# Row maxima of causal attention from four of nine split products, two heads at a time in separate row groups of TensorE

## The chip, the core and the metric

The kernel runs on one core of a Trainium2 chip. The metric is device time in microseconds (us) of one execution, the median of several runs. Engines are called by the names of the profile: PE (TensorE, matmul), PEld (its weight loads), DVE (VectorE), ACT (ScalarE), POOL (GpSimd), SP (the queue that issues most DMAs).

## The reference

One transformer layer on 8 batches of 512 tokens with 128 features, all in fp32:

- six modulation vectors per batch from `silu(c) @ wmod`; layernorm of `x`, scaled and shifted by two of them;
- causal attention with 16 heads of 8 features: `q = h Wq'`, `k = h Wk' / sqrt(8)`, `v = h Wv'`, softmax of `q k'` under the causal mask, times `v`; layernorm of the result, times `Wo`, gated, added to `x`;
- a second modulated layernorm; a router picks 2 of 8 experts per token by `sigmoid(h conf_w' + conf_b) * wealth`, softmax over the two bids, and each expert computes `down(silu(gate h) * up h)` with 512 hidden features; the weighted sum is gated and added to `x`.

The softmax needs a shift per row, so that no exponential overflows. Any shift near the row's maximum gives the same result up to rounding, since numerator and denominator carry the same factor.

## The kernel before, in words

The work has two stages. Attention (with the router of earlier batches woven in) takes 32 steps, one for each batch `b` and group `g` of four heads. Then the tokens, sorted by expert in DRAM, go through 71 tiles of 128 rows. The second stage is not touched by the change.

Each of q and k (fp32) is split into three bf16 parts whose sum is the fp32 value. The parts go to DRAM (`q_out`, `k_out`) and come back stacked (`stacks_in`, L376): for one head, 72 rows, which are 8 features x 9 pairs of parts. One bf16 matmul over these 72 rows gives a score block with fp32 accuracy.

For each step, TensorE does three things with the stacks, for three different steps at once:

- `nat` (L466), for the step two ahead: scores with the queries on the partitions, to find each row's maximum. There are 16 blocks (4 heads x 4 blocks of 128 queries, 512, 384, 256 or 128 keys wide), in 11 units (`nat_blocks`, L51). Each block is a 72-row matmul (L474) and a mask added on the diagonal by a 128-column matmul of an identity (L476). A unit fills one of four PSUM banks of `psN`. DVE reduces it in one pass (`maxima`, L1036) to negated maxima, and frees the bank; unit k waits until the unit that held its bank before, normally k-4, is reduced.
- `scores` (L488), for this step: the same products with the keys on the partitions, 10 units in two banks of `psT`. Two more rows of the stacks (74 in all) hold the negated maxima, so that the shift is part of the matmul. The maxima get there by `max_high`, `max_low` (DVE), `turn_max` (a transposition on PE, L519, into 32 columns), `keep_max` (ACT) and a DMA (`max_rows`, SP, L386). ACT takes the exponentials (L815) and POOL clears what lies above the diagonal (L1461).
- `values` (L505), fp32, for this step and the one before: exponentials times `vaug`, the values of four heads with a column of ones. Each head's weights have 32 columns (8 values, the one, 23 zeros), so that the four heads lie in four separate groups of 32 columns of the array, and fill all 128 partitions of `psO`.

The order on every engine is written out by hand: a step has 11 slots `k` (L593 for PE, DVE's and ACT's `step` likewise), and in each slot PE does `nat` unit k, `scores` unit k, and then what else is due: values behind slots 1, 3, 5 and 9; `turn_values` (L513) in slot 2 (3 for g = 2), `turn_max` in slot 4 (5 for g = 2); the projections of the next batches in slots 6, 7 and 10; the router's transposition in slot 8 (L566) and expert scores in slot 10 (L575, one row of weights, and L578) for g = 0. DVE does, in slot k, `maxima` unit k and pieces of the router's chain (`route`), of layernorms and of splits. Each engine works strictly in its own order, and waits on semaphores: `st_in` (stacks landed), `m_in` (max rows landed), `nat_full` and `nat_done` (a bank filled, reduced), `exp_done`, `masked`.

SP's order in a step (L389): it waits until the scores of the step before are done, issues the two stack loads for the step three ahead, then waits for this step's max rows and issues them, then the parts of the next batch. `nat` of a step needs its stacks one step after they were asked for.

Steps 0 to 6 and the last five are written out; those between run in loops on every engine.

## Time and profile before

| | |
|---|---|
| median of 3 runs | 778.65 us (768.03 to 780.59) |
| profiled execution | 773.41 us, span of the core 771.6 us |
| mean granted TensorE clock over the span | 0.908 |
| attention steps | 51.95 to 452.7 us of the span |
| busy: PE, DVE, ACT, POOL | 84%, 65%, 44%, 41% of the span |

A row of the trace names the engine, the line of the kernel, what is written and read, and the shapes; `x8` says that eight instructions are merged into one row. In square brackets stands how long the engine was idle before, and what ended that. A matmul's duration includes its way through the array, so the next one starts before it ends: the pace is read from starts.

### The profile page before, as it was taken

What the parts mean: (1) busy time and instruction counts of PE and PEld (TensorE: products, weight loads), DVE (VectorE), ACT (ScalarE), POOL (GpSimd) and SP (SyncE); (2) the same over time, 40 slices, a digit from 0 to 9 for tenths busy, and PEclk for the clock granted to TensorE, in tenths of its full rate; (3) what the DMA queues carried; (4) which work ended last, traced back from release to release, by engine and by line L of the source; (5) the groups of instructions that cost most, each with busy time, mean ns of one, the idle gap of its engine ahead of it and who ended that gap; (6) DMA issues with size and microseconds to landing.
All of it is one profiled execution on the core that took longest, in us unless ns stands there. A gap on an engine that the chain in (4) does not pass through costs nothing.

```text
span 771.6 us, 17044 instructions
## 1 busy us (share of the span) xinstructions
PE 647.6 (84%) x4319; PEld 369.6 (48%) x4320; DVE 498.2 (65%) x1608; ACT 340.9 (44%) x669; POOL 317.2 (41%) x443
## 2 busy tenths in 40 slices
PE   4789998997998989989989964159999999999920
PEld 1344444454454444544535424036666666666610
DVE  4898773986786876866867725525655566666536
ACT  1136673764665664655647742013333333333300
POOL 4105241536545455464565473703333333333334
PEclk9999996999997997998989985569999999999975
DMA  5707574252431422421421000311111111111156
GB/s 143 237 10 239 173 222 129 80 169 60 132 90 54 167 60 76 154 67 54 157 80 40 9 21 1 97 44 43 43 41 41 41 41 45 45 42 42 29 151 189
DMA packets 71140, 68.65 MB, mean 89 GB/s; under 512 B 8530, under 2 KB 64210, under 8 KB 71106
## 3 DMA queue, kind: packets, MB, share of 16 engines
q1 hardware_dynamic: 66786, 59.26, 26.7%
q0 software_dynamic: 4320, 8.99, 3.7%
q8 instruction: 16, 0.26, 0.1%
q14 instruction: 18, 0.15, 0.1%
HBM read 36.92 MB, written 31.03 MB: 88 GB/s over the span
## 4 chain that ended last, share of the span: by engine, by line
PE 67%; DVE 11%; issue 7%; POOL 4%; ACT 4%; DMA 4%; another core or an unknown queue 1%; SPq 1%; DVEq 0%; POOLq 0%; ACTq 0%
PE psO L505 9%; PE psO L726 8%; PE psN L707 8%; PE psT L488 8%; PE psN L708 8%; PE psN L474 8%; PE psT L716 4%; PE psN L476 3%; POOL dispatched L1496 2%; DVE negm L1036 2%; PE psM L513 2%; ACT probs L815 1%; PE psM L531 1%; DMA kst_all<-k_parts_dram 1%
## 5 line engine op out<-in xcount | busy, mean ns | idle before, releaser
L1036 DVE TENSOR_REDUCE negm<-psN 128x1 f32<-128x512 f32 (+3 forms) x352 | 216.4, 635 | 84.6 <-PE psN L476 74.1
L815 ACT ACTIVATE probs<-psT 128x512 f32<-128x512 f32 x320 | 184.0, 597 | 114.9 <-PE psT L488 96.2
L474 PE MATMUL psN<-kst_all,qst_all 72*128 72x256 bf16 (+3 forms) x512 | 149.7, 329 | 7.2 <-DMA kst_all<-k_parts_dram 4.9
L488 PE MATMUL psT<-qst_all,kst_all 74*128 74x384 bf16 (+3 forms) x512 | 129.8, 316 | 17.3 <-ACT probs L815 14.1
L1567 POOL DMA_INDIRECT expert_out<-kst_all,dest x71 | 68.5, 965 | 168.7 <-DVE kst_all L1376 164.3
L1461 POOL TENSOR_SCALAR_AFFINE_SELECT probs<-probs 128x512 f32<-128x512 f32 x128 | 80.5, 645 | 119.3 <-ACT probs L815 118.4
L924 ACT ACTIVATE probs<-psN 128x512 f32<-128x512 f32 x71 | 42.4, 597 | 169.1 <-PE psN L708 169.1
L476 PE MATMUL psN<-maskts,identb 128*128 128x128 bf16 x512 | 107.6, 235 | 0.0
L505 PE MATMUL psO<-probs,vaug 128*32 128x512 f32 (+3 forms) x1024 | 104.7, 484 | 0.8 <-POOL probs L1461 0.8
L1352 DVE TENSOR_TENSOR probs<-probs,psN 128x512 f32<-128x512 f32 x71 | 48.7, 686 | 83.0 <-ACT probs L924 81.9
L474 PEld LDWEIGHTS psN<-kst_all,qst_all 72*128 72x128 bf16 x512 | 53.1, 105 | 96.4 <-DVE negm L1036 48.4
L726 PE MATMUL psO<-down_w,probs 128*128 x568 | 75.2, 275 | 0.8 <-DVE kst_all L1376 0.6
L707 PE MATMUL psN<-gate_w,probs 128*128 x142 | 73.9, 602 | 1.2 <-issue 0.6
L708 PE MATMUL psN<-up_w,probs 128*128 x142 | 73.4, 599 | 0.0
L488 PEld LDWEIGHTS psT<-qst_all,kst_all 74*128 74x128 bf16 x512 | 42.9, 102 | 56.3 <-ACT probs L815 24.1
L726 PEld LDWEIGHTS psO<-down_w,probs 128*128 128x128 f32 x568 | 69.0, 192 | 1.3 <-issue 1.3
L1496 POOL DMA_INDIRECT dispatched<-rows,slots x56 | 55.3, 987 | 17.6 <-issue 15.2
L476 PEld LDWEIGHTS psN<-maskts,identb 128*128 128x128 bf16 x512 | 54.2, 106 | 10.5 <-issue 6.7
L716 PEld LDWEIGHTS psT<-identf,probs 128*128 128x128 f32 x284 | 35.5, 141 | 37.1 <-issue 36.5
L708 PEld LDWEIGHTS psN<-up_w,probs 128*128 128x128 f32 x142 | 27.3, 192 | 34.5 <-issue 34.5
L716 PE MATMUL psT<-identf,probs 128*128 128x128 f32 x284 | 42.7, 273 | 0.1
L931 ACT ACTIVATE probs<-psT 128x512 f32<-128x512 f32 x71 | 42.1, 593 | 1.0 <-PE psT L716 1.0
(213 smaller groups left out, 790.9 us busy)
## 6 DMA issues: line engine op xcount, KB each, us to landing
q_parts_dram<-qparts SPq DMA_DIRECT2D x24, 384.0 KB, 3.3
k_parts_dram<-kparts SPq DMA_DIRECT2D x24, 384.0 KB, 2.8
qst_all<-q_parts_dram SPq DMA_DIRECT2D x32, 288.0 KB
kst_all<-k_parts_dram SPq DMA_DIRECT2D x32, 288.0 KB
kst_all<-dispatched SPq DMA_DIRECT2D x71, 66.0 KB, 1.9
probs<-expert_out SPq DMA_DIRECT2D x16, 256.0 KB, 4.9
xall<-in_x SPq DMA_DIRECT2D x8, 256.0 KB, 4.2
gate_w<-in_gateT SPq DMA_DIRECT2D x4, 512.0 KB, 5.0
```

Source lines behind the costliest of these rows:

```text
L474: pe.matmul(psN[:, k % NBANKS, col:col + w], qst[g][0:KROWS, j, tb * P:(tb + 1) * P], kst[g][0:KROWS, j, 0:w], start=True, stop=False)
L476: mm = pe.matmul(psN[:, k % NBANKS, col + w - P:col + w], identb[:], maskts[:], start=False, stop=True)
L488: mm = pe.matmul(psT[:, u % TBANKS, col:col + S - P * blk], kst[g][0:KALL, j, blk * P:(blk + 1) * P], qst[g][0:KALL, j, blk * P:S], start= ...
L505: mm = pe.matmul(psO[32 * j:32 * j + 32, blk * P:S], vaug[:, blk, g * J + j, :], probs[:, g % 2, o:o + w], start=(c == 0), stop=(c == TB - 1))
L707: pe.matmul(psG[par], xgT[par], gate_w[:, bass.ds(e, 1), :], start=True, stop=True)
L708: pe.matmul(psU[par], xgT[par], up_w[:, bass.ds(e, 1), :], start=True, stop=True).then_inc(gu_full, 1)
L716: mm = pe.transpose(psH[:, c * P:(c + 1) * P], hh[par][:, c * P:(c + 1) * P], identf[:])
L726: mm = pe.matmul(psY, hhT[par][:, c * P:(c + 1) * P], down_w[:, bass.ds(e, 1), c, :], start=(c == 0), stop=(c == FC - 1))
L815: nc.scalar.activation(probs[:, g % 2, 512 * u:512 * (u + 1)], psT[:, u % TBANKS, :], ACT.Exp, scale=SOFTMAX_SCALE).then_inc(exp_done, 1)
L1036: nc.vector.tensor_reduce(dst, src, axis=AX.X, op=ALU.max, negate=True).then_inc(nat_done, 1)
L1461: gp.affine_select(out=v, in_=v, compare_op=ALU.is_ge, fill=0.0, base=0, pattern=[[0, J], [1, P]], channel_multiplier=-1).then_inc(masked, 1)
L1496: gp.indirect_dma_start(xd[:, :], bass.IndirectOffsetOnAxis(ap=slots_of(b)[:, k, n:n + 1], axis=0), rows_of(b)[:, n, :], None).then_inc(di ...
```

## The change

- `nat` reads new tiles: `qnat`, `knat`, two of each, with 32 rows per head (8 features x the first four of the nine pairs of parts) at partitions 0, 32, 64 and 96. They are loaded by SP with two DMAs per step (`nats_in`), ahead of the stacks, for the step three ahead.
- A unit of `nat` is now two heads with the same query block: two 32-row matmuls into two banks, then two masks. There are 8 units per step, in slots 0, 1, 2, 4, 5, 6, 7 and 8 (`NAT_AT`); they use two pairs of banks, and unit k waits until unit k-2 is reduced. DVE takes the maxima of both heads in one pass over both banks.
- The stacks are now waited for by `scores`, no longer by `nat`.
- `vaug` has 9 columns per head instead of 32. The rest of `psO` is cleared once at the start by DVE, and PE waits for that; POOL no longer clears `vaug`.
- At the start SP issues the loads for steps 0 and 1 first, those for steps 2 and 3 after `nat` of steps 0 and 1.

```diff
-NAT = 11
+NPARTS = 4
+NAT = 2 * TB
+NAT_AT = {0: 0, 1: 1, 2: 2, 4: 3, 5: 4, 6: 5, 7: 6, 8: 7}
...
+SLOTS = 11
+NPAIRS = NBANKS // 2
...
+def nat_block(k):
+    tb = TB - 1 - k // 2
+    return tb, 2 * (k % 2), P * (tb + 1)
...
-        vaug = sb("vaug", [P, TB, H, 32])
+        vaug = sb("vaug", [P, TB, H, D + 1])
...
+            def nats_in(b, g):
+                for dst, src in ((qnat[g % 2], qd), (knat[g % 2], kd)):
+                    sp.dma_start(dst[:], src[bass.ds(b * E + g * J * D, J * D)]
+                                 .rearrange("r a b t -> r (a b) t")[:, 0:NPARTS]).then_inc(nt_in[g], 16)
...
                     hold("sp", sp, t_full, UNITS * (4 * b + g))
+                    nats_in(*step_at(b, g, 3))
                     stacks_in(*step_at(b, g, 3))
...
             hold("sp", sp, qk_out, 96)
+            nats_in(0, 0)
+            nats_in(0, 1)
             for g in range(G):
                 sp.wait_ge(consts_ready, g + 1)
                 stacks_in(0, g)
+            sp.wait_ge(nat_full, NAT)
+            nats_in(0, 2)
             max_rows(0, 0)
+            sp.wait_ge(nat_full, 2 * NAT)
+            nats_in(0, 3)
...
             def nat(b, g, k):
                 if k == 0:
-                    pe.wait_ge(st_in[g], 32 * (b + 1))
-                ago = freed_by(k, NAT, NBANKS)
-                if not (isinstance(b, int) and NAT * (4 * b + g) + k < ago):
-                    pe.wait_ge(nat_done, NAT * (4 * b + g) + k + 1 - ago)
-                for col, j, tb, w in nat_blocks(k):
-                    pe.matmul(psN[:, k % NBANKS, col:col + w], qst[g][0:KROWS, j, tb * P:(tb + 1) * P],
-                              kst[g][0:KROWS, j, 0:w], start=True, stop=False)
-                    mm = pe.matmul(psN[:, k % NBANKS, col + w - P:col + w], identb[:], maskts[:],
-                                   start=False, stop=True)
+                    pe.wait_ge(nt_in[g], 32 * (b + 1))
+                if not (isinstance(b, int) and NAT * (4 * b + g) + k < NPAIRS):
+                    pe.wait_ge(nat_done, NAT * (4 * b + g) + k + 1 - NPAIRS)
+                tb, j0, w = nat_block(k)
+                for i in range(2):
+                    o = 32 * (j0 + i)
+                    pe.matmul(psN[:, 2 * (k % 2) + i, 0:w], qnat[g % 2][o:o + 32, tb * P:(tb + 1) * P],
+                              knat[g % 2][o:o + 32, 0:w], start=True, stop=False)
+                for i in range(2):
+                    mm = pe.matmul(psN[:, 2 * (k % 2) + i, w - P:w], identb[:], maskts[:], start=False, stop=True)
                 mm.then_inc(nat_full, 1)
 
             def scores(b, g, u):
                 if u == 0:
+                    pe.wait_ge(st_in[g], 32 * (b + 1))
                     pe.wait_ge(m_in[g], 16 * MPARTS * (b + 1))
...
-                    mm = pe.matmul(psO[32 * j:32 * j + 32, blk * P:S], vaug[:, blk, g * J + j, :],
+                    mm = pe.matmul(psO[32 * j:32 * j + D + 1, blk * P:S], vaug[:, blk, g * J + j, :],
                                    probs[:, g % 2, o:o + w], start=(c == 0), stop=(c == TB - 1))
...
-                for k in range(NAT):
-                    if there(b, g, 2):
-                        nat(*step_at(b, g, 2), k)
+                for k in range(SLOTS):
+                    if there(b, g, 2) and k in NAT_AT:
+                        nat(*step_at(b, g, 2), NAT_AT[k])
...
+            V.memset(psO[:], 0.0).then_inc(og_clear, 1)
...
-                dst = negm[:, g % 2, blocks[0][1]:blocks[-1][1] + 1, blocks[0][2]]
-                src = psN[:, k % NBANKS, 0:w * len(blocks)].rearrange("p (h s) -> p h s", s=w)
+                tb, j0, w = nat_block(k)
+                dst = negm[:, g % 2, j0:j0 + 2, tb]
+                src = psN[:, 2 * (k % 2):2 * (k % 2) + 2, 0:w]
                 nc.vector.tensor_reduce(dst, src, axis=AX.X, op=ALU.max, negate=True).then_inc(nat_done, 1)
...
-            gp.memset(vaug[:], 0.0).then_inc(vaug_set, 1)
-            hold("pool", pool, vaug_set, 1)
             gp.memset(vaug[:, :, :, D:D + 1], 1.0).then_inc(vaug_set, 1)
```

## Rows read from the trace of the kernel before

**Rows 1.** The page: busy time of each engine (share of the span), instructions.

```profile
PE 647.6 (84%) x4319; PEld 369.6 (48%) x4320; DVE 498.2 (65%) x1608; ACT 340.9 (44%) x669; POOL 317.2 (41%) x443
```

**Rows 2.** Windows, one step each: length, busy time by engine, clock, DMA share, GB/s.

```profile
72.70:83.17 10.47, 10.22 (x88) 4.86 (x87) 7.14 (x16) 6.67 (x14) 5.28 (x5) 1.00 0.63 168
119.36:135.50 16.14, 16.14 (x100) 8.27 (x98) 7.75 (x16) 7.24 (x13) 3.34 (x5) 0.62 0.39 105
252.14:264.96 12.82, 11.97 (x102) 6.54 (x101) 10.20 (x21) 8.73 (x19) 7.49 (x8) 1.00 0.44 149
264.96:276.67 11.71, 11.44 (x99) 5.91 (x97) 10.90 (x43) 8.29 (x18) 4.26 (x12) 1.00 0.48 144
276.67:292.09 15.42, 12.60 (x100) 6.62 (x100) 9.01 (x25) 6.93 (x16) 9.35 (x12) 0.89 0.23 60
292.09:307.43 15.34, 13.90 (x94) 6.97 (x92) 9.44 (x28) 7.97 (x17) 7.24 (x12) 0.78 0.23 62
```

**Rows 3.** Timeline of PE, 211 to 215 us: start, duration, instruction.

```profile
211.34 0.38 PE L474 MATMUL psN<-kst_all,qst_all 72*128 72x512 bf16 x1
211.56 0.22 PE L476 MATMUL psN<-maskts,identb 128*128 128x128 bf16 x1
211.61 0.38 PE L488 MATMUL psT<-qst_all,kst_all 74*128 74x512 bf16 x1
...
213.21 0.60 PE L513 MATMUL psM<-identf,oT 128*128 128x128 f32 x4
213.65 0.38 PE L474 MATMUL psN<-kst_all,qst_all 72*128 72x512 bf16 x1
...
214.24 0.43 PE L505 MATMUL psO<-probs,vaug 128*32 128x128 f32 x8
214.60 0.34 PE L474 MATMUL psN<-kst_all,qst_all 72*128 72x384 bf16 x1
```

**Rows 4.** Timeline of PE around L519 (295 us) and L575 (209 us).

```profile
295.32 0.38 PE L488 MATMUL psT<-qst_all,kst_all 74*128 74x384 bf16 x2
295.63 0.23 PE L519 MATMUL psM<-identb,mparts 128*32 128x128 bf16 x1
295.80 0.34 PE L474 MATMUL psN<-kst_all,qst_all 72*128 72x384 bf16 x1
...
209.45 0.22 PE L476 MATMUL psN<-maskts,identb 128*128 128x128 bf16 x1
209.60 0.40 PE L575 MATMUL psM<-confb,onesrow 1*128 1x32 f32 x2
```

**Rows 5.** Groups by form, DVE L1036: count, busy us, mean ns, idle before.

```profile
L1036 DVE TENSOR_REDUCE negm<-psN 128x1 f32<-128x512 f32 x128 | 86.6, 683 | 16.7 <-PE psN L476 11.9 <-issue 3.5
L1036 DVE TENSOR_REDUCE negm<-psN 128x1 f32<-128x384 f32 x128 | 67.8, 549 | 23.2 <-PE psN L476 20.7 <-remote 2.0
L1036 DVE TENSOR_REDUCE negm<-psN 128x2 f32<-128x512 f32 x64 | 43.1, 685 | 12.8 <-PE psN L476 9.5 <-remote 3.1
```

**Rows 6.** Timelines of PE and DVE in the step from 264 us (g = 1).

```profile
264.27 0.38 PE L474 MATMUL psN<-kst_all,qst_all 72*128 72x512 bf16 x1
...
265.17 0.69 DVE L1036 TENSOR_REDUCE negm<-psN 128x1 f32<-128x512 f32 x1
...
270.51 0.55 DVE L1036 TENSOR_REDUCE negm<-psN 128x1 f32<-128x384 f32 x1
```

**Rows 7.** Windows of 3 us, columns as in rows 2.

```profile
285.00:288.00 3.00, 0.79 (x7) 0.53 (x8) 1.12 (x2) 1.21 (x4) 0.95 (x1) 1.00 0.13 45
288.00:291.00 3.00, 3.00 (x19) 1.19 (x20) 1.33 (x3) 0.97 (x2) 2.94 (x4) 0.58 0.32 80
```

**Rows 8.** Timeline of SP and PE in the early steps, 110 and 118 us.

```profile
110.14 1.21 SPq L386 DMA_DIRECT2D qst_all<-mrow  x2
...
118.19 0.61 PE L474 MATMUL psN<-kst_all,qst_all 72*128 72x512 bf16 x1 [3.62 <-DMA kst_all<-k_parts_dram]
...
118.59 0.15 PEld L488 LDWEIGHTS psT<-qst_all,kst_all 74*128 74x128 bf16 x1 [0.28 <-DMA qst_all<-mrow]
```

More of the change, by code:

```diff
@@ L51 @@
 C_TOK, C_E0, C_W0, C_W1 = 128, 129, 130, 131
-def nat_blocks(k):
-    if k < 4:
-        return [(0, k, 3, 512)]
-    if k < 8:
-        return [(0, k - 4, 2, 384)]
-    if k < 10:
-        return [(0, 2 * (k - 8), 1, 256), (256, 2 * (k - 8) + 1, 1, 256)]
-    return [(P * j, j, 0, P) for j in range(J)]
+def nat_block(k):
+    tb = TB - 1 - k // 2
+    return tb, 2 * (k % 2), P * (tb + 1)
 def exp_blocks(u):
@@ L109, in adaln_attention_moe @@
         kst_all = sb("kst_all", [P, G, J, S], BF16)
+        qnat = [sb(f"qnat{g}", [P, S], BF16) for g in range(2)]
+        knat = [sb(f"knat{g}", [P, S], BF16) for g in range(2)]
         qst = [qst_all[:, g] for g in range(G)]
@@ L241, in adaln_attention_moe @@
         qk_out = sem("qk_out")
+        nt_in = [sem(f"nat_in{g}") for g in range(G)]
         st_in = [sem(f"stack_in{g}") for g in range(G)]
@@ L251, in adaln_attention_moe @@
             sem("lnT_full"), sem("lnT_ready"), sem("wo_full"), sem("proj_ready"), sem("x1_ready"))
-        out_done = sem("out_done")
+        og_clear = sem("og_clear")
         banks = [psN[:, i] for i in range(NBANKS)] + [psT[:, i] for i in range(TBANKS)]
@@ L641, in _ @@
             pe.matmul(psM[0:B, :], csil[:], wm[:, 2 * E:6 * E], start=True, stop=True).then_inc(mod8_full, 1)
+            pe.wait_ge(og_clear, 1)
             pe.wait_ge(ident_ready, 3)
@@ L858, in step @@
             def step(b, g):
-                for k in range(NAT):
+                for k in range(SLOTS):
                     if g == 0 and k == 0 and has_batch(b + 1) and not (isinstance(b, int) and b == 0):
@@ L1031, in maxima @@
                     hold("dve", dve, m_parts, 4 * b + g - 1)
-                blocks = nat_blocks(k)
-                w = blocks[0][3]
-                dst = negm[:, g % 2, blocks[0][1]:blocks[-1][1] + 1, blocks[0][2]]
-                src = psN[:, k % NBANKS, 0:w * len(blocks)].rearrange("p (h s) -> p h s", s=w)
+                tb, j0, w = nat_block(k)
+                dst = negm[:, g % 2, j0:j0 + 2, tb]
+                src = psN[:, 2 * (k % 2):2 * (k % 2) + 2, 0:w]
                 nc.vector.tensor_reduce(dst, src, axis=AX.X, op=ALU.max, negate=True).then_inc(nat_done, 1)
@@ L1146, in step @@
             def step(b, g):
-                for k in range(NAT):
+                for k in range(SLOTS):
                     if isinstance(b, int) and (b, k) == (0, 5) and g < 2:
@@ L1159, in step @@
                             route(b - 2, 25)
-                    if there(b, g, 2):
-                        maxima(*step_at(b, g, 2), k)
+                    if there(b, g, 2) and k in NAT_AT:
+                        maxima(*step_at(b, g, 2), NAT_AT[k])
                     if has_batch(b - 2):
@@ L1255, in _ @@
             ones_rows(3)
-            dve.wait_ge(vaug_set, 2)
+            dve.wait_ge(vaug_set, 1)
             place_v(0)
```

## The prediction

> **What bounds the kernel now.** I read the page's busy shares first, then busy time step by step, then single instructions of TensorE and VectorE. TensorE is busy for 84% of the span, VectorE for 65% [rows 1]. The change touches only the 32 attention steps (one batch, four heads), which run from 51.95 to 452.7 us; before and behind them the instructions stay, but for the first two sets of row maxima, a clear and a copy. In those steps [rows 2] three states are to be seen. Without the router's work a step takes 10.5 us and TensorE is busy for 10.2 of them. In the steady state, the step with g = 0 takes 12.82 us and the one with g = 1 takes 11.71: TensorE is busy 11.97 and 11.44, VectorE 10.20 and 10.90. So two engines are nearly full at once. The steps with g = 2 and 3 take 15.4 and 15.3 us with a mean granted clock of 0.89 and 0.78.
>
> What TensorE is full with is read from starts, since busy time counts the tail of each matmul. At the full clock, 512 bf16 columns go from one start to the next in 0.22 us (211.34 to 211.56), 128 mask columns in 0.05 (211.56 to 211.61) [rows 3]. Between matmuls of the ordinary shape there is no pause at all.
>
> **The change part by part.**
>
> TensorE's columns. A step's maxima take 16 matmuls of 512, 384, 256 and 128 columns for four heads, 5120 columns, plus 16 masks. The masks stay, one per block. If two heads really run side by side, 2560 column times are left: 5 x 0.22 = 1.1 us less per step. Does the array overlap such a pair? The trace has this only for the other direction: the eight value matmuls of 128 columns, in four separate 32-column groups, take 0.36 us up to the next start (214.24 to 214.60), while four ordinary fp32 ones take 0.44 (213.21 to 213.65) [rows 3]: eight in a row would take 0.88. So groups of columns overlap. For groups of rows no row exists; the bounds are full overlap (1.1 us per step) and none (0). I take full overlap, as the nearest row does it. The Trainium skill, page "TensorE: Matmul & The Clock Gate", section "Part 3: Packing small matmuls", says the same of separate row groups and gives 3.07 times for four of them; no run here shows it.
>
> Switches. Whenever TensorE goes from the whole array to a part of it, or back, there is a pause [rows 4]: the scores at 295.32 stream 512 columns, 0.22 us, and the 32-column transposition starts 0.31 behind them (0.09 pause); from there 0.17 pass to the next matmul, whose predecessor had 128 columns (0.05): 0.12. The matmul with one row of weights at 209.60 is the nearest to the new form, since it uses few rows: it starts 0.15 behind a 128-column mask, a pause of 0.10. The Trainium skill, page "TensorEngine Tiling (Array Packing)", section "Key Properties", has the rule: changing the tiling mode drains the engine. The trace agrees, with 0.09 to 0.12 us each; the page gives no duration. Now the count. A pair of 32-row matmuls stands between scores or values before it and a whole-array mask behind it. The exit to the mask is new in all 8 pairs. The entry is new where whole-array work goes before: slots 1, 7 and 8, slot 0 in half of the steps (behind a projection or the expert scores), slot 5 for g = 2; in slots 2, 4 and 6 the values or the transposition have switched already. That makes 11.75 new switches, 1.2 us per step. The trace does not show how much two weight loads of 128 columns behind a pause add; between 0 and the 0.05 us of a 128-column stream per pair, up to 0.4 per step; I take 0 and keep the end. So TensorE gains 1.1 and pays 1.2: +0.1 us per step, +3 in 30 steps.
>
> VectorE's passes. One pass over 512 columns takes 0.683 us, over 384 0.549, over two blocks of 256 0.685 [rows 5]: 0.134 per 128 columns and 0.15 fixed. Before: 4 x 0.683 + 4 x 0.549 + 3 x 0.685 = 6.98. After: 2 x (1.219 + 0.951 + 0.685 + 0.415) = 6.54. 0.4 us less per step, worth something only where VectorE is late.
>
> The looser queue becomes tight. Before, four banks hold four units, and unit k waits for unit k-4. After, pair k waits for pair k-2, and the big pairs come first: the sixth pair (slot 6) needs the first four reduced, 3584 of 5120 columns; before, slot 6 needed unit 2, 1536 columns. For g = 1 [rows 6]: the step's first matmul starts at 264.27, its first pass at 265.17, and VectorE works without a hole up to the fifth pass (slot 4), which runs from 270.51 to 271.0. Up to there it has reduced 2432 columns; after, 1152 more, 1.2 us by the slope above less one fixed part that overlaps: +1.1. So slot 6 starts no earlier than 0.9 + 5.8 + 1.1 + 0.1 = 7.9 us into the step. Behind it TensorE has three pairs (0.2), six masks (0.3), six switches (0.6), four scores (0.9), the projection (0.9) and a values block (1.1): 4.0. That makes 11.9 against 11.2 to 11.7 now. For g = 0 VectorE has 0.7 us less work, so I put +0.4 there, 0.6 for g = 1, 0.4 together for the other two, whose VectorE is 1.5 to 1.9 us emptier [rows 2]. That is 1.4 per batch; six batches have the router's work: +8.
>
> The clock. Rows show that TensorE's clock falls from the full level (2.4 GHz) to half (1.2) after it has waited: of 285 to 288 it is busy 0.79 us, and from 288 to 291 the granted clock is 0.58 [rows 7]. The changed kernel streams 1.1 us less per step, pauses 1.2 us more, and has a wait of one to two us ahead of slot 6, in steps that now keep the full clock. Price: the g = 2 step ran at 0.89 for 15.42 us, 1.7 us lost [rows 2]; I take one more such stretch per batch, 6.5 x 1.7 = +11. Its bounds: none (0), and a step wholly at low clock, as the one at 119.36, 16.14 us at 0.62 against 10.47 [rows 2], 5.7 more per step.
>
> The loads. Each step issues two more DMAs (128 KB each) on SP, ahead of the stacks and the max rows. They are asked for one whole step before use, as the stacks were, and are smaller; the scores wait for stacks that were asked for three steps ago. At one place this shows: at 118.19 TensorE had waited 3.6 us for a stack, but the scores right behind were held until 118.59 by the max rows, issued at 110.14 behind that stack [rows 8]. They stay behind it, with 256 KB more ahead: +1 us, not a gain. Elsewhere nothing. SP's two new waits at the start stand for maxima that the next SP step needs anyway. The POOL clear of the value weights goes, on an engine that is busy for 41% [rows 1], and a VectorE clear of the output bank comes, both ahead of the first step: nothing. Weights of 9 columns instead of 32 change no streamed column: nothing.
>
> Sum: 3 + 8 + 11 + 1 = +23 us on the profiled execution's 773.4 (span 771.6): 796, rounded to 795. The median of the runs shown is 778.65, that is 5 above the profiled one; 795 is 2.1% over it. Two per cent, 15.6 us, is about what can be told from no change.
>
> **The rivals.**
>
> R1, nothing is left over: the wait ahead of slot 6 is made up in slots 9 and 10, which have no maxima any more, and the clock keeps its level. For it: the g = 1 sum gives 11.9 against 11.7. Then +3 to +5: 777. Chance 0.20.
>
> R2, faster: the pauses are smaller for groups of rows than the 0.09 to 0.12 of the rows, so that TensorE keeps its 1.1 us in the steps in which it waits for nobody (the first six and the low-clock ones, where the column time doubles, some 16 of 32), and VectorE's 0.4 us shortens the g = 1 steps. 16 x 1.1 + 7 x 0.4 = 20: 753. It decides at a pause under 0.05 us. Against it: the pause is alike in all three switches. Chance 0.14.
>
> R3, the change does not do what it says: pairs run one after the other. Then 1.1 us more per step, +34 on the forecast: 829. Against it: the column groups. Chance 0.08.
>
> R4, the clock stays low: more idle time keeps it at half for whole steps. With one step in four, 7 x 5.7 = 40 in place of the 11: 824. Chance 0.18.
>
> The forecast has 0.40.
>
> **How the numbers follow.** 795 is the likeliest case; its own range is 784 to 808 (clock term 0 to 22, weight loads up to 12 in all, coupling 4 to 14, not all at one end). The range reaches down into R1 and R2's upper part and up into R3 and R4: 766 to 830. Faster by over 2% (under 763): R2's greater part, 0.12. Within: R1, two fifths of the forecast, the rest of R2: 0.38. Slower (over 794): 0.50.
>
> **What would show it.** Right: a pause near 0.10 us before and after each pair; the two matmuls of a pair starting within 0.02 us; passes of 1.22 and 0.95 us; TensorE waiting for VectorE's maxima at slot 6; more windows with a clock under 1. Wrong: pauses under 0.05 (R2), starts of a pair 0.2 apart (R3), a g = 1 step under 11.5 us, a clock at 1.00 in g = 0 and 1.

## The result and the profile after

The changed kernel takes 838.87 us (median of 10 runs, 824.74 to 860.50) beside 778.30 for the kernel before (10 runs, 764.76 to 781.20): a ratio of 1.077, 95% interval 1.067 to 1.087. The forecast was 795 with a range of 766 to 830. A ratio compares undisturbed runs only, so it need not be that of two medians: for e5, e6 and e8 below it counts three of 13 runs of the kernel before and lies 0.5 to 1.3 points above the ratio of the medians, for e12 to e14 two of seven, and lies 2 points above. The profiled execution took 839.15 us, its span is 837.3: 65.7 us more than the 771.6 of before.

The page, busy time by engine (answers to [rows 1]), and the granted clock in 40 slices of the span, in tenths of full speed:

```profile
PE 702.9 (84%) x4319; PEld 354.4 (42%) x4320; DVE 492.3 (59%) x1513; ACT 348.4 (42%) x669; POOL 316.6 (38%) x442
...
PEclk9999998577687689899898569756999999999985
```

TensorE has half the columns of the maxima to stream and is busy 55 us longer. The clock line says why. Before, the same line of its page reads:

```profile
PEclk9999996999997997998989985569999999999975
```

After, the seventh to the fifteenth slice (21 us each) all stand at 5 to 8; before, single ones do.

Windows of the changed kernel (columns as in [rows 2]): the steps with g = 0 to 3 of batch 4, then the g = 2 step of batch 1, then the first three steps, all that follow up to the end of the attention steps, and both together:

```profile
305.88:318.83 12.95, 12.00 (x103) 5.68 (x101) 9.86 (x19) 9.00 (x19) 7.54 (x8) 1.00 0.46 148
318.83:331.53 12.70, 10.63 (x97) 4.67 (x96) 10.52 (x38) 8.51 (x18) 4.00 (x12) 1.00 0.47 150
331.53:346.63 15.10, 12.08 (x101) 5.46 (x101) 8.57 (x23) 7.04 (x15) 8.65 (x11) 0.93 0.29 81
346.63:360.58 13.95, 12.98 (x93) 5.02 (x91) 8.82 (x25) 8.31 (x16) 8.28 (x13) 0.83 0.31 86
141.01:160.09 19.08, 18.64 (x99) 7.69 (x97) 6.97 (x12) 7.06 (x13) 3.72 (x5) 0.50 0.40 112
53.35:104.11 50.76, 50.33 (x241) 16.78 (x239) 24.40 (x53) 21.56 (x40) 14.35 (x16) 1.00 0.41 129
104.11:522.02 417.91, 376.38 (x2685) 160.04 (x2683) 254.91 (x666) 232.81 (x456) 182.72 (x276) 0.80 0.35 104
53.35:522.02 468.67, 426.72 (x2924) 176.81 (x2922) 279.30 (x718) 254.36 (x496) 197.07 (x292) 0.83 0.35 107
```

The same stretches of the kernel before:

```profile
51.95:83.17 31.22, 30.59 (x240) 14.72 (x239) 24.48 (x61) 20.84 (x41) 14.13 (x16) 1.00 0.59 176
83.17:452.68 369.51, 338.08 (x2687) 172.95 (x2685) 261.64 (x748) 225.96 (x456) 182.23 (x276) 0.92 0.34 101
51.95:452.68 400.73, 368.67 (x2926) 187.67 (x2924) 286.12 (x808) 246.80 (x496) 196.35 (x292) 0.93 0.36 107
```

Three things are to be seen. Where the clock is little disturbed, the change costs nothing: batch 4 takes 12.95 + 12.70 + 15.10 + 13.95 = 54.70 us, against 12.82 + 11.71 + 15.42 + 15.34 = 55.29 [rows 2]. The first three steps take 19.5 us more. And from there to the end of the attention steps it takes 48.4 more, at a mean clock of 0.80 in place of 0.92. The sum, 67.9, is the whole loss and a little more. Of the 48.4, 10 are added idle time of TensorE (41.5 us against 31.4); in the rest it is busy longer, with fewer columns to stream.

Since the clock has two levels, a mean of 0.83 over 468.67 us is 2 x 0.17 x 468.67 = 159 us at half; before, 2 x 0.07 x 400.73 = 56. "Low time" below is always this, from the window of a run's attention steps; the two digits of the mean leave it up to 5 us either way, and it is that of one execution. 103 us more at half clock can cost up to half of that, 52, enough for what the 48.4 hold beside the waits. In the trace's record of the granted clock there are 9 low stretches behind the first three steps in both profiles (before, the ninth has only begun when the attention steps end): before they last 6.5 us in the mean and 13.7 at most, after 18.2 and 41. So in these two the clock does not fall more often. It comes back later. In a second profile of the changed kernel (e0 below) it does both: 13 stretches, of 15.2 us in the mean.

The early loss is the same thing before the clock first rises. The column of the granted clock reads 1.00 there, and is wrong or not yet kept: the pace is read from starts. The timeline of PE in the kernel before, 52 us:

```profile
52.24 0.63 PE L488 MATMUL psT<-qst_all,kst_all 74*128 74x512 bf16 x1
52.66 0.53 PE L474 MATMUL psN<-kst_all,qst_all 72*128 72x512 bf16 x1
53.03 0.22 PE L476 MATMUL psN<-maskts,identb 128*128 128x128 bf16 x1
53.09 0.38 PE L488 MATMUL psT<-qst_all,kst_all 74*128 74x512 bf16 x1
53.31 0.38 PE L474 MATMUL psN<-kst_all,qst_all 72*128 72x512 bf16 x1
```

At 52.24, 512 columns take 0.42 us to the next start, at 53.09 they take 0.22. In this profile of the changed kernel the rise comes 50 us later. Its timeline of PE at 95 and at 104 us, twice the scores of 512 columns and what comes next:

```profile
95.39 0.63 PE L505 MATMUL psT<-qst_all,kst_all 74*128 74x384 bf16 x2
95.95 0.29 PE L536 MATMUL psM<-identb,mparts 128*32 128x128 bf16 x1
...
103.70 0.38 PE L505 MATMUL psT<-qst_all,kst_all 74*128 74x512 bf16 x1
104.01 0.39 PE L490 MATMUL psN<-knat,qnat 32*128 32x512 bf16 x2
```

With the pause of a switch behind them they take 0.56 us there and 0.31 here. Eight value matmuls of 512 columns, which take 0.98 us at 329.39, still take 1.83 at 100.48: the rise lies at about 102 us.

The kernel alone does not fix when the rise comes. By the record it lies at 53.0 us in the profile before and at 102.3 in the one after, the earliest and the latest of all profiles taken for this document; in the second profile of the changed kernel (e0) it lies at 81.2 and the three steps take 42.5 us, and in two runs with the queue and the columns of the kernel before (e2, e8) at 60.6 and 59.6. So part of the 19.5 us is the chance of these two executions.

### The profile page after: what moved, and what is told of

It is laid out like the page before. It is cut to its first block, busy times and chain, and to the rows that moved or that the text cites. A ratio compares the mean times of both kernels' runs of the same rounds, so it can differ in the third digit from the quotient of the medians.

```text
span 837.3 us, 16952 instructions
## 1 busy us (share of the span) xinstructions
PE 702.9 (84%) x4319; PEld 354.4 (42%) x4320; DVE 492.3 (59%) x1513; ACT 348.4 (42%) x669; POOL 316.6 (38%) x442
## 4 chain that ended last, share of the span: by engine, by line
PE 67%; DVE 13%; issue 11%; ACT 3%; DMA 2%; SPq 1%; POOL 1%; DVEq 1%; another core or an unknown queue 0%; POOLq 0%; ACTq 0%
PE psO L522 9%; PE psT L505 8%; PE psO L744 8%; PE psN L725 7%; PE psN L726 7%; PE psN L490 6%; PE psN L493 5%; DVE negm L1054 4%; PE psT L734 4%; PE psM L530 2%; PE psM L548 1%; PE psM L570 1%; PE psM L552 1%; PE psT L717 1%; DVE probs L1421 1%
## 5 line engine op out<-in xcount | busy, mean ns | idle before, releaser
L1054 DVE TENSOR_REDUCE negm<-psN 128x2 f32<-128x1024 f32 (+3 forms) x256 | 207.7, 820 | 140.3 <-PE psN L493 129.1
L833 ACT ACTIVATE probs<-psT 128x512 f32<-128x512 f32 x320 | 187.6, 595 | 173.2 <-PE psT L505 163.4
L505 PE MATMUL psT<-qst_all,kst_all 74*128 74x384 bf16 (+3 forms) x512 | 148.8, 364 | 11.6 <-ACT probs L833 6.5
L522 PE MATMUL psO<-probs,vaug 128*9 128x512 f32 (+3 forms) x1024 | 116.6, 534 | 0.0
L490 PE MATMUL psN<-knat,qnat 32*128 32x256 bf16 (+3 forms) x512 | 95.9, 363 | 20.2 <-DVE negm L1054 20.1
L493 PE MATMUL psN<-maskts,identb 128*128 128x128 bf16 x512 | 84.8, 257 | 0.0
L490 PEld LDWEIGHTS psN<-knat,qnat 32*128 32x128 bf16 x512 | 25.5, 94 | 139.7 <-DVE negm L1054 77.2
L505 PEld LDWEIGHTS psT<-qst_all,kst_all 74*128 74x128 bf16 x512 | 51.4, 117 | 22.5 <-ACT probs L833 14.1
L493 PEld LDWEIGHTS psN<-maskts,identb 128*128 128x128 bf16 x512 | 30.9, 102 | 54.0 <-issue 43.6
L949 ACT ACTIVATE probs<-psT 128x512 f32<-128x512 f32 x71 | 42.0, 592 | 1.0 <-PE psT L734 1.0
L726 PEld LDWEIGHTS psN<-up_w,probs 128*128 128x128 f32 x142 | 27.3, 192 | 34.5 <-issue 34.5
```

Source lines behind the costliest of these rows:

```text
L490: pe.matmul(psN[:, 2 * (k % 2) + i, 0:w], qnat[g % 2][o:o + 32, tb * P:(tb + 1) * P], knat[g % 2][o:o + 32, 0:w], start=True, stop=False)
L493: mm = pe.matmul(psN[:, 2 * (k % 2) + i, w - P:w], identb[:], maskts[:], start=False, stop=True)
L505: mm = pe.matmul(psT[:, u % TBANKS, col:col + S - P * blk], kst[g][0:KALL, j, blk * P:(blk + 1) * P], qst[g][0:KALL, j, blk * P:S], start= ...
L522: mm = pe.matmul(psO[32 * j:32 * j + D + 1, blk * P:S], vaug[:, blk, g * J + j, :], probs[:, g % 2, o:o + w], start=(c == 0), stop=(c == T ...
L726: pe.matmul(psU[par], xgT[par], up_w[:, bass.ds(e, 1), :], start=True, stop=True).then_inc(gu_full, 1)
L833: nc.scalar.activation(probs[:, g % 2, 512 * u:512 * (u + 1)], psT[:, u % TBANKS, :], ACT.Exp, scale=SOFTMAX_SCALE).then_inc(exp_done, 1)
```

## What TensorE waits for now

The waits of TensorE behind the first three steps: in us in total, how often, the longest. Kernel before:

```profile
PE psT L488 <- ACT probs L815: 13.8, 13, 2.4
...
PE psN L474 <- DVE negm L1036: 1.6, 3, 1.0
PE psM L519 <- DVE on L1046: 1.0, 5, 0.2
```

The changed kernel:

```profile
PE psN L490 <- DVE negm L1054: 14.4, 21, 2.6
PE psM L536 <- DVE on L1064: 9.0, 11, 1.1
PE psT L505 <- ACT probs L833: 6.5, 5, 1.8
```

Waits for VectorE's passes and for `normalise` have grown from 2.6 us to 23.4, those for ScalarE's exponentials have shrunk from 13.8 to 6.5. Of the two that have grown, one is the foreseen one, before a pair (L490) for the pass that frees its banks. The other was not foreseen: `turn_max` (now L536) needs `psM`, which `normalise` (L1060, L1064) frees, and `normalise` stands on VectorE behind the third pass. The timelines of DVE and of PE in the g = 1 step of batch 4:

```profile
322.09 0.96 DVE L1054 TENSOR_REDUCE negm<-psN 128x2 f32<-128x768 f32 x1
...
323.07 0.25 DVE L1060 RECIPROCAL rec<-psM 128x16 f32<-128x16 f32 x1
323.35 0.29 DVE L1064 TENSOR_TENSOR on<-psM,rec 128x128 f32<-128x128 f32 x1
```

```profile
323.79 0.22 PE L536 MATMUL psM<-identb,mparts 128*32 128x128 bf16 x1 [1.07 <-DVE on L1064]
...
326.11 0.28 PE L490 MATMUL psN<-knat,qnat 32*128 32x256 bf16 x2 [0.91 <-DVE negm L1054]
...
359.63 0.39 PE L490 MATMUL psN<-knat,qnat 32*128 32x512 bf16 x2
359.95 0.29 PE L493 MATMUL psN<-maskts,identb 128*128 128x128 bf16 x2
360.08 0.38 PE L505 MATMUL psT<-qst_all,kst_all 74*128 74x512 bf16 x1
360.39 0.39 PE L490 MATMUL psN<-knat,qnat 32*128 32x512 bf16 x2
```

The last four rows show a pair with its pauses. `x2` is two matmuls side by side: 512 columns each, and 0.32 us to the mask, 0.22 of stream [rows 3] and 0.10 of pause; from the scores at 360.08 to the next pair 0.31, a pause of 0.09. That is the prediction's 0.09 to 0.12 [rows 4].

The Trainium skill, page "TensorE: Matmul & The Clock Gate", section "A second HAM failure mode: psum-queue depth-cycling", tells of a kernel in which short idle times between groups of matmuls, as they cycle through PSUM banks, make the clock swing between its two levels. The trace agrees as far as the levels and the waits go, with the 23.4 us above; what this trace adds is that the low stretches get longer, 18.2 us in the mean against 6.5.

## The experiments

Theories in the order in which they came. A: the narrow value weights lower the clock. B: half the columns and the pauses do. C: the tighter queue makes TensorE wait, and the waits do. D: the waits are only beside it. E: the clock falls as often in every kernel, and what counts is how soon it comes back.

**e1_wide_values**, the changed kernel with 32 value columns a head again.

```diff
...
-mm = pe.matmul(psO[32 * j:32 * j + D + 1, blk * P:S], vaug[:, blk, g * J + j, :],
+mm = pe.matmul(psO[32 * j:32 * j + 32, blk * P:S],
+               vflat[:, (D + 1) * (H * blk + g * J + j):(D + 1) * (H * blk + g * J + j) + 32],
                probs[:, g % 2, o:o + w], start=(c == 0), stop=(c == TB - 1))
...
```

> The changed kernel, with the value matmuls 32 columns wide again (23 of them read the neighbouring heads' values; those output rows are not used). Theory A (the narrow value weights, 36 instead of 128 columns of the array in use, cost TensorE its clock): low-clock time in the attention steps falls from 164 us to 60 to 80 us, time 775 to 795 us. Theory B (the maxima alone do it: half the columns streamed, and the pauses): no change, 820 to 840 us, low-clock time 130 to 180 us.

Measured: 854.87 us (819.45 to 877.65, 4 runs; before on that chip 763.08), low time 152 us. **e2_values9**, the kernel before with 9 columns, and the one clear of `psO` that goes with them:

```diff
-vaug = sb("vaug", [P, TB, H, 32])
+vaug = sb("vaug", [P, TB, H, D + 1])
...
```

> The kernel before with value weights of 9 columns, and nothing else of the change. Theory A: low-clock time rises from 58 us to over 110 us, 805 to 830 us. Theory B: as before, 765 to 781 us, low-clock time 50 to 70 us.

Measured: 763.44, ratio 1.004 (1.001 to 1.008), low time 56 us. Neither low time is where A had it: theory A falls twice over.

**e3_pairs72**, the pairs, banks and passes of the change, but on the whole array with 72 rows: no half columns, no switches of tile, 32 value columns, and no loads beside the stacks.

```diff
-pe.matmul(psN[:, 2 * (k % 2) + i, 0:w], qnat[g % 2][o:o + 32, tb * P:(tb + 1) * P],
-          knat[g % 2][o:o + 32, 0:w], start=True, stop=False)
+pe.matmul(psN[:, 2 * (k % 2) + i, 0:w], qst[g][0:KROWS, j0 + i, tb * P:(tb + 1) * P],
+          kst[g][0:KROWS, j0 + i, 0:w], start=True, stop=False)
...
```

> The eight units of two heads, the two pairs of banks and the one VectorE pass per pair of the change, but the 72-row stacks on the whole array, one head after the other, and 32 value columns: no switch is added and no column is taken away. If the tighter queue to VectorE costs by itself: about 8 us more than before, 780 to 790 us. If it is the clock alone (A or B): 768 to 782 us.

Measured: 806.44, ratio 1.056 (1.046 to 1.065), low time 143 us: longer than either case had it. So the queue alone, that is the pairs with their banks, passes and slots, costs most of what the change costs; B alone falls. Behind the first three steps e3 has 9 low stretches of 14.8 us in the mean. In one of them, from 262.62 to 283.10, the trace shows no wait of TensorE at all.

**e4_twice**, the changed kernel with each pair issued twice.

```diff
+                              knat[g % 2][o:o + 32, 0:w], start=True, stop=True)
+                for i in range(2):
+                    o = 32 * (j0 + i)
+                    pe.matmul(psN[:, 2 * (k % 2) + i, 0:w], qnat[g % 2][o:o + 32, tb * P:(tb + 1) * P],
```

> The changed kernel with every pair of 32-row matmuls issued twice, the second overwriting the first: 1.1 us more of streaming per step at the full clock, 35 us in 32 steps. If the time were TensorE's work: 835 to 875 us. Theory B: the streamed columns bring the clock back, and with more work the time falls, to 790 to 815 us. Theory A: the clock stays low, and the time rises to 850 us or more.

Measured: 831.72 (824.20 to 848.45), ratio 1.093 (1.079 to 1.106), low time 82 us in place of 159. 2560 column times more per step are 5 x 0.22 = 1.1 us, 35 us in 32 steps. The time lies in none of the three ranges. By the ratio it is 1.6 points, 12 us, above the change's, with intervals that overlap, so the columns cost less than their 35 us; the clock is back sooner in this profile: 9 low stretches again, of 9.5 us in the mean in place of 18.2.

**e5_normalise_first**, **e7_small_first** and both, **e11_both**, with the changed kernel run again beside it (**e0_after_again**). e5 moves `normalise` on VectorE ahead of the third pass; e7 turns the order of the pairs round.

```diff
+                    if k == (3 if g == 2 else 2) and there(b, g, -2):
+                        normalise(*step_at(b, g, -2))
                     if there(b, g, 2) and k in NAT_AT:
                         maxima(*step_at(b, g, 2), NAT_AT[k])
...
-                    if k == (3 if g == 2 else 2) and there(b, g, -2):
-                        normalise(*step_at(b, g, -2))
```

```diff
-    tb = TB - 1 - k // 2
+    tb = k // 2
```

> The changed kernel with one edit: on VectorE, normalise stands ahead of the third pair pass instead of behind it, so that the turn of the maxima (L536) does not wait for a 0.96 us pass. Theory C (the tighter queue to VectorE makes TensorE wait about 1 us at two places of a step, and after such waits the granted clock falls and stays at half for a step): the wait at L536 (1.07 us in the g=1 step from 318.8) falls under 0.4, time at half clock within the 32 attention steps falls from 164 us to under 120, and the time falls by 20 to 50 us under the changed kernel's. Rival D (what lowers the clock is the shorter stream of 32-row pairs and its pauses, the waits are only beside it): the wait shrinks, the low time stays at 140 us or more, and the time moves by less than 12 us.

> The changed kernel with one edit: the eight pair units go the other way round, the 128-column ones first and the 512-column ones last, so that the 1.22 us passes stand in slots 7 and 8, behind the turn of the maxima, and the 0.42 us ones in slots 0 and 1. TensorE's and VectorE's work is the same. Theory C: the waits before L536 and before the fourth and sixth unit get shorter, the low time falls under 120 us, and the time by 15 to 50 us, unless the long passes now hold the end of the step up instead. Rival D: low time 140 us or more, time within 12 us of the changed kernel's.

> The changed kernel itself, so that it stands on one chip beside the two that follow: 820 to 845 us, ratio 1.06 to 1.09, low time within the 32 steps 130 to 180 us. Theories say nothing here; it is the yardstick for e11_both.

> The changed kernel with both reorderings: normalise ahead of the third pass, and the small units first. Theory C (waits of the tighter queue make the clock fall): both waits go, low time under 60 us, time 780 to 800 us. Theory E (the clock falls as often in every kernel, 9 to 11 times; what differs is how soon it comes back, and that needs a stretch in which TensorE hardly pauses, which the changed kernel with its shorter stream and its pauses cannot give at half clock): the number of falls stays 7 to 11, the low stretches stay long, low time 60 to 120 us, time 795 to 815 us.

Measured: e5 807.89 (800.73 to 817.43), ratio 1.064 (1.046 to 1.081), low time 85; e7 805.10 (794.75 to 824.42, before on that chip 767.84), low time 85; e0 842.14, ratio 1.078 (1.069 to 1.088), low time 198; e11 801.93, ratio 1.025 (1.014 to 1.037), low time 76. e5 and e7 are as C had them, and not as D; the low time of e0 is above what was expected. One statement moved and one line turned round win back 5.3 of the 7.8 per cent, on one chip and with the same work on every engine. The windows of e0 show the loss plainest; batch 4, g = 0 to 3:

```profile
293.91:306.87 12.96, 12.01 (x103) 5.68 (x101) 9.87 (x19) 9.01 (x18) 7.55 (x8) 1.00 0.40 128
306.87:322.64 15.77, 13.79 (x95) 6.02 (x93) 10.64 (x38) 8.82 (x18) 5.12 (x13) 0.71 0.42 135
322.64:341.76 19.12, 18.68 (x103) 8.65 (x101) 8.64 (x23) 7.16 (x13) 7.57 (x9) 0.53 0.18 53
341.76:358.59 16.83, 15.12 (x93) 5.55 (x91) 9.14 (x25) 8.40 (x16) 8.18 (x13) 0.70 0.34 95
```

The timeline of PE in the second of them:

```profile
311.83 0.22 PE L536 MATMUL psM<-identb,mparts 128*32 128x128 bf16 x1 [1.07 <-DVE on L1064]
...
314.15 0.39 PE L490 MATMUL psN<-knat,qnat 32*128 32x256 bf16 x2 [0.91 <-DVE negm L1054]
```

And windows of 3 us there:

```profile
310.00:313.00 3.00, 1.93 (x25) 0.83 (x21) 2.65 (x11) 1.48 (x4) 0.64 (x1) 1.00 0.31 85
313.00:316.00 3.00, 2.09 (x18) 1.45 (x11) 2.85 (x13) 1.00 (x3) 0.97 (x3) 0.56 0.74 200
...
337.00:340.00 3.00, 3.00 (x20) 1.35 (x19) 1.02 (x2) 1.08 (x2) 1.22 (x2) 0.50 0.00 0
340.00:343.00 3.00, 3.00 (x26) 0.65 (x18) 1.39 (x3) 1.16 (x2) 2.82 (x3) 0.89 0.47 116
```

By the record the clock falls at 313.34, behind the first of two waits of about 1 us and 0.1 us into the second, and stays at half up to 340.6, though from 314.15 on TensorE waits for only 0.4 us more (12.96 + 15.77 + 19.12 + 16.83 = 64.68 a batch). In five batches of e0 a stretch of 27.3 us begins at this place, one about every 65 us. The same steps of e11, where one of the two waits is gone:

```profile
275.26:288.59 13.33, 11.96 (x103) 5.60 (x101) 10.08 (x18) 8.86 (x19) 7.38 (x8) 1.00 0.41 130
288.59:300.38 11.79, 10.35 (x97) 4.73 (x95) 10.49 (x39) 8.50 (x18) 4.07 (x12) 1.00 0.54 178
300.38:313.38 13.00, 10.95 (x99) 5.46 (x99) 8.08 (x22) 6.93 (x15) 6.89 (x9) 1.00 0.30 82
```

Time and low time of e11 are as E had them; it misses C's 800 us by 2, and C's 60 us of low time by 16. But low stretches there are 13 in e0, of 15.2 us in the mean, and 8 in e11, of 9.8: E's first half, that the clock falls as often in every kernel, does not hold. Nor does the sum of the waits decide: behind the first three steps TensorE is idle for 40.2 us in e0 and for 41.4 in e11. What is gone in e11 are the waits at `turn_max`, 9.9 us in 12 pieces in e0; those for a pass are at most 1.0 us in place of 1.9. And even these do not decide alone: in the changed kernel's first profile the same two waits stand in the g = 1 step of batch 4 (323.79 and 326.11 above), and its clock is 1.00. Whether one such pair of waits brings the clock down is not settled by these runs; that the clock falls beside it in some steps, and that this is dear, is seen.

**e6_delay**, the kernel before with 1024 more elements to reduce on VectorE ahead of each `normalise`, so that TensorE waits there.

```diff
...
+nc.vector.tensor_reduce(idle[:], identb[:].unsqueeze(1).broadcast_to([P, 8, P]), axis=AX.X, op=ALU.max)
 dve.wait_ge(og_full, 4 * b + g + 1)
```

> The kernel before with one edit: VectorE runs one extra maximum over 8 x 128 elements (about 1.1 us) ahead of each normalise, so that TensorE waits about that much longer at one place of each step; its own work is unchanged, whole-array and 32 columns. Theory C: the low time within the steps rises from 58 us to over 100, and the time by 40 us or more, beyond the 32 waits times at most 1.1 us (35 us). Rival D: the low time stays within 15 us of 58, and the time rises by the waits alone, 0 to 35 us.

Measured: 783.19, ratio 1.025 (1.011 to 1.038), low time 50 us. Waits of 0.7 to 1.3 us at `turn_max`, on the old stream of columns, leave the low time where it was: here rival D was right, and C in its plain form ("a wait of 1 us brings the clock down") falls. But the first rise comes at 79.2 us in this profile and the first three steps take 43.3, which is 12 of the 17 us by which the attention steps grew; whether the waits do that too, one profile does not show. **e8_before_first**, the same move as e5 in the kernel before:

> The kernel before with normalise moved ahead of the third pass on VectorE (0.69 us). Theory C: the waits there are short already (0.36 us at 268.84), so the gain is small: 0 to 15 us less than before, low time 40 to 60 us. Rival D: no difference, within 4 us.

Measured: 767.34, ratio 1.012 (1.005 to 1.019), low time 39 us: no gain, where TensorE had waited 1.0 us in all (0.20 at 268.84, not 0.36). By the ratio it is a little slower than either case had it, by the medians (767.34 and 767.84) the same as before.

**e10_half_columns** and **e13_columns_pauses** part the columns from the pauses, under the old queue (`psN` is cleared once at the start, since half of each wide block is no longer written).

```diff
-    pe.matmul(psN[:, k % NBANKS, col:col + w], qst[g][0:KROWS, j, tb * P:(tb + 1) * P],
-              kst[g][0:KROWS, j, 0:w], start=True, stop=False)
+    c0 = w // 2 if w > P else 0
+    pe.matmul(psN[:, k % NBANKS, col + c0:col + w], qst[g][0:KROWS, j, tb * P:(tb + 1) * P],
+              kst[g][0:KROWS, j, c0:w], start=True, stop=False)
...
```

```diff
+if k < 8:
+    pe.matmul(psN[:, k % NBANKS, 0:8], qst[g][0:32, 0, 0:P], kst[g][0:32, 0, 0:8], start=True, stop=True)
```

> The kernel before with 2304 of the 5120 columns that the maxima's matmuls stream in a step left out (only the second half of each row block is multiplied where it is over 128 wide; the maxima are then of partly stale values). Bank rotation, passes on VectorE, whole-array tiles: as before, no added pause and no added wait. Theory C: no wait is added, so the low time stays within 15 us of 58 and the time falls by 0 to 25 us. Theory E: less work makes the clock return later; falls stay 8 to 11, low time 80 us or more, time 0 to 40 us above before.

> The kernel of e10_half_columns (before with 2304 of 5120 columns of the maxima left out) with one matmul of 32 rows and 8 columns ahead of each of the first eight units of a step, so that the tile size switches 16 times a step, as in the changed kernel; queue and passes as before. At full clock 16 pauses of about 0.1 us are 1.6 us a step, which give back the columns' 0.96 us and up to 0.6 us more: by stream and pauses alone 0 to 20 us above before. Theory E: the low stretches grow longer on top, low time over 100 us against 58 in e10_half_columns, time 30 to 70 us above before. Theory C: low time 50 to 90 us, time 0 to 25 us above before.

Measured: e10 762.32, ratio 0.978 (0.972 to 0.984), low time 55 us; e13 791.66, ratio 1.031 (1.026 to 1.037), low time 93 us. Fewer columns alone make the kernel faster: E, as it was written for e10, falls, and C was right. The 16 pauses put 5.4 points on top (two chips; 3.7 by the medians of all runs). That is between the theories: the time is at the end of C's range, the low time 3 us past it and short of E's 100. Nor is it the length of the pauses: in e13 the steps at full clock are as long as those of before [rows 2], with all 16 pauses in them. Windows of e13, batch 3 with g = 0, batch 5 with g = 1 and with g = 3:

```profile
208.60:221.45 12.85, 12.28 (x109) 6.92 (x109) 10.32 (x21) 8.77 (x18) 7.39 (x8) 1.00 0.42 137
...
336.55:348.18 11.63, 11.60 (x108) 6.52 (x107) 10.83 (x43) 8.45 (x19) 4.27 (x12) 1.00 0.49 154
...
364.03:381.55 17.52, 17.52 (x100) 8.42 (x101) 9.50 (x28) 8.42 (x17) 7.11 (x11) 0.55 0.18 52
```

By the record of the granted clock, e10 has 12 low stretches of 4.8 us in the mean, e13 has 9 of 10.6, and its first three steps end 43.2 us after they began, against 32.0. So with the pauses the clock does not fall more often in these two; it stays down longer. That the pauses do this wherever they stand is not shown: e3, without them, has stretches of 14.8 us, as long as the 15.2 of e0, and e6, without them, a first rise as late as e13's (79.2 and 79.3 us). What sets the length of a stretch stays open.

**e12_pairs72_both** is e3 with the two reorderings of e11, so that the 32 rows, with their loads and the 9 value columns, part it from e11.

> The pair units on the whole array (72 rows, 32 value columns, as in e3_pairs72: no switches of tile size, columns as before) with both reorderings of e11_both. Theory C (the queue is all of it): with its waits gone it stands within 1.5% of before, low time 40 to 80 us. Theory E (the pauses of the 32-row tiles keep the clock low): also near before, and by 1 to 3% better than e11_both, which has the pauses. If it is not better than e11_both (1.025), the rest is in the pair structure still, not in the rows.

Measured: 787.80 (the kernel before on that chip 783.18), ratio 1.027 (1.016 to 1.039), low time 66 us, 9 stretches of 7.6 us. e11 with 32-row pairs has 1.025: by the ratios, fewer columns and pauses cancel, as the prediction's -1.1 and +1.2 had it; by the medians of all runs (1.006 and 1.025) e11 is 2 points worse, as E had it. Between the two these runs do not decide. What both lack to the kernel before, 0.6 to 2.7 points in e12, stays with the pair structure; which part of it, no run shows.

**e9_before_filler**, **e14_more_filler** and **e15_both_filler** put spare matmuls into TensorE's longest waits: in the kernel before, in the same with one place more, and in e11.

```diff
+for _ in range({(0, 9): 6, (1, 5): 4}.get((g, k), 0)):
+    pe.matmul(psN[:, k % NBANKS, 0:S], qst[g][0:KROWS, 0, 0:P], kst[g][0:KROWS, 0, 0:S],
+              start=True, stop=True)
```

```diff
+if isinstance(b, int) and (b, g, k) == (2, 0, 0):
+    for _ in range(40):
+        pe.matmul(psN[:, k % NBANKS, 0:P], identb[:], maskts[:], start=True, stop=True)
...
```

> The kernel before with spare matmuls put where it waits longest for ScalarE and its clock then falls: six 512-column ones ahead of the tenth unit in each g=2 step (the wait of 2.15 us before L488 at 287.94) and four ahead of the sixth unit in each g=3 step (1.44 us at 297.63). They write a bank that is overwritten at once. Theory E and C alike: the low stretches of 3.4 and 6.8 us in the g=2 and g=3 steps go, low time falls from 58 to under 25 us, and the time by 10 to 25 us under before. Rival: the spare work only delays VectorE's passes and the time rises by up to 1 us a step of those, 0 to 15 us.

> The kernel of e9_before_filler with 40 more spare matmuls of 128 columns in the one wait for a transfer at the start of the g=2 step of batch 1 (2.5 us, behind which the clock lay at half for 27 us in e9_before_filler). Theories C and E alike: that stretch goes or shrinks under 10 us, low time under 25 us, time 0 to 12 us under e9_before_filler's ratio of 0.989. Rival: the stretch comes anyway at the next wait, and nothing changes within 4 us.

> The kernel of e11_both with spare matmuls at the same two places as in e9_before_filler (six pairs ahead of the eighth unit of the g=2 steps, four pairs ahead of the fifth of the g=3 steps). If waits start the low stretches: low time from 79 us to under 45, time 8 to 20 us under e11_both. If the pauses by themselves bring the clock down: low time stays over 65 us, and the time is the same or up to 10 us longer, for the added work.

Measured: e9 768.99, ratio 0.989 (0.980 to 0.998), low time 40 us; e14 765.57, ratio 1.000 (0.987 to 1.013), low time 8 us; e15 815.11 (796.02 to 824.96, before on that chip 783.18), low time 97 us. The windows of the g = 2 and g = 3 steps of batch 4 in e9, against 15.42 and 15.34 us at 0.89 and 0.78 [rows 2]:

```profile
293.17:307.01 13.84, 12.30 (x106) 6.64 (x105) 8.53 (x24) 6.91 (x15) 7.91 (x11) 1.00 0.15 40
307.01:319.95 12.94, 11.73 (x98) 5.79 (x96) 9.56 (x29) 8.07 (x16) 8.51 (x13) 1.00 0.30 91
```

So work that is thrown away, put into a wait, keeps the clock up in these steps, and they get shorter for it: e9 has 3 low stretches in all, e14 has 2. As a kernel, e9 is about 1% faster than before, with more low time and less gain than expected (one stretch of 27.3 us from 125.7 on is left); e14 has the low time that was expected, but by the ratio its time can't be told from before (765.57 beside 783.18 by the medians). e15 missed what was expected: in its profile the third and the fourth step run at half clock (20.0 and 19.0 us from scores to scores) in spite of the spare pairs, and its time leaves the case open.

## Why the prediction was wrong

**The failed step is the clock term**: "one more such stretch per batch, 6.5 x 1.7 = +11". It priced a count of stretches, each as long as those of before. Measured: 9 stretches as before, but of 18.2 us in place of 6.5, in the first profile, 13 of 15.2 us in the second (e0); and a first rise that comes 49 and 28 us later. That is some 48 us behind the first three steps and 19 in them, 59 and 11 in e0, where 11 stood; the 10 us of added waits are among the 48. R4 ("the clock stays low") was the case that came nearest, at a chance of 0.18 and a size of 40; with one step in four at half clock it was nearly right on the steady batches of e0 (the g = 2 step, 0.53), but there half of the g = 1 step and some of g = 3 go with it, and no case had the first steps. The prediction had the row for a long stretch, the step at 119.36 that ran to 16.14 us at 0.62 [rows 2], and took it for a bound and for R4, not for the likeliest case. The runs tie most of the low clock to the queue and the order of its units (e3, e11); why the stretches grow so long there stays open.

**The queue** was right in its place and one wait short. The sixth pair waits 0.91 us and starts at 326.11, 8.1 us behind the step's first pair (317.97), where 7.9 was worked out. The wait of 1.07 at L536 was left out: `maxima` got a pass of 0.95 us where one of 0.68 stood, and what was queued behind it on VectorE was `normalise`, for which TensorE waits. For g = 1 the step grew by 0.99 us, not 0.6; for g = 0 by 0.13, not 0.4: together 1.1 where 1.0 stood. As time at full clock the term was right; with the low clock that comes with it, it is the larger part of everything: without rows, columns and pauses it costs 5.6% (e3), and another order of the same work wins 5.3 points (e11).

**Columns, overlap and pauses** were right as work at full clock: two 32-row matmuls side by side, 0.09 to 0.10 us per switch, nothing for the weight loads. That their sum is near zero holds by the ratios of e11 and e12 and not by their medians. What was missed is that under the old queue the pauses cost 3.7 to 5.4 points, with a clock that stays low longer (e13 against e10).

**VectorE's passes** were right. Groups of DVE by form in the changed kernel, the longest and the shortest of the four (answer to [rows 5]), against 1.219 and 0.415 by the slope:

```profile
L1054 DVE TENSOR_REDUCE negm<-psN 128x2 f32<-128x1024 f32 x64 | 77.9, 1222 | 73.4 <-PE psN L493 72.9
...
L1054 DVE TENSOR_REDUCE negm<-psN 128x2 f32<-128x256 f32 x64 | 27.0, 423 | 29.2 <-PE psN L493 24.7 <-remote 3.8
```

**Value columns at nothing** were right (e2, 1.004), and **the early loads** nearly: the wait of 3.6 us [rows 8] is now 2.94 before the scores at 140.39, 0.7 us shorter where 1 us more was put, and the g = 2 step behind it ran at half clock throughout, the 19.08 us shown above. R1 and R2 would have needed the clock to hold; e10 shows that R2's columns are worth 2% when it does and nothing else is changed. R3 was wrong.

## What to carry to other kernels

Where two engines are nearly full, price a change by where it makes TensorE wait and by the clock there, before the columns that it saves: the saved stream was worth 2%, and the queue that came with it cost more than twice that. When a buffer queue is made shallower, list what stands behind the longer pass on the consuming engine and who waits for it; here one statement moved and one order turned round won back two thirds of the loss. Do not price a low stretch by how long such stretches were before: 6.5 us in the mean became 15 to 18. And take more than one profile of a kernel before a single phase of it is explained: the first three steps took 50.8 us in one execution of the changed kernel and 42.5 in another.

## What was not expected of the hardware

- Work thrown away can cost little or pay: 35 us more of columns raised the time by about 12 by the ratio (e4), and spare matmuls in a wait shortened the g = 2 and g = 3 steps of batch 4 by 1.6 and 2.4 us (e9).
- The clock stayed at half from 314 to 340 us while TensorE waited for 0.4 us in all (e0), in a stream with 16 changes of tile a step. Under the old queue such changes go with stretches twice as long (4.8 us in e10, 10.6 in e13); but without any of them the pairs of e3 have 14.8 us, and one stretch of 20.5 us without a wait.
- Before the clock's first rise the column of the granted clock reads 1.00 while 512 columns take 0.42 us. The rise came at 53.0 us before and at 102.3 after, but in the same changed kernel run again at 81.2; the three steps up to there took 19.5 and 11.3 us more.
